# A graph-transformer block on one core: a PSUM bank, an input tile, maxima, relus and two squares change places

### Which function is being tuned?

```python
xn = layernorm(x)                                   # x: 625 x 768
# GNN: 12 heads = 3 layers x 4 heads, over 20625 edges (src -> dst)
x1 = relu(xn @ W_ah + b_ah)
for W, a_s, a_d, b in 3 layers:                     # all three read x1
    h = (x1 @ W).reshape(N, 4, 192)
    as_n, ad_n = (h * a_s).sum(-1), (h * a_d).sum(-1)
    e = leaky_relu(as_n[src] + ad_n[dst], 0.2)
    p = exp(e - segment_max(e, dst)[dst])
    alpha = p / (segment_sum(p, dst)[dst] + 1e-16)
    xs.append(relu(segment_sum(alpha * h[src], dst) + b))
gnn = relu(concat(xs) @ W_out + b_out)
# mix: q, k, v = xn @ w_qkv; q and k divided by their norms over the rows
mix = (per-channel products of q, k and v) @ w_proj + b_proj
x = x + gnn + mix
# FFN block: 12-head attention, global layernorm, top-2 of 8 experts, global layernorm
return x + ffn(layernorm(x))
```

### What does the change do?

- The bank of the step `bounds` is 4 or 5 instead of 6 or 7.
- The fifth input tile (`x_tile(4)` on VectorE, `normalize(4)` on ScalarE) comes after the relu of the second product `("ah", 1, 0)` instead of ahead of it.
- The last `countT` comes ahead of `asT`.
- The maxima of head 7 come on VectorE after the division of `agg` 1 instead of after `("mix", 3, 0)`.
- On ScalarE the relu of a `gT` step comes ahead of that step's softmax parts.
- The sums of squares of `("mix", 4, 1)` and `("mix", 5, 0)` are made at `agg` 4 and `agg` 8.

```diff
@@ -145,7 +145,7 @@
         banks[:] = which
 
     between |= {(0, 0): lambda: (x_step("biasT", width=1, where=[6, 7]), x_step("edgesT", width=1, where=[6, 7])),
-                (0, 1): lambda: (x_step("bounds", width=1, where=[6, 7]), x_step("xnT", 3, where=[2, 3])),
+                (0, 1): lambda: (x_step("bounds", width=1, where=[4, 5]), x_step("xnT", 3, where=[2, 3])),
                 (0, 2): lambda: x_step("xnT", 4, where=[6, 7]), (0, 3): lambda: use_banks(0, 1, 2, 3, 6, 7)}
     use_banks(0, 1, 4, 5)
     h_steps("ah", between)
@@ -163,8 +163,8 @@
             before_sums.append(psum.last[b])
         psum.last[b] = "heads"
     banks = [0, 1, 2, 3, 7]
+    x_step("countT", NT - 1)
     x_step("asT")
-    x_step("countT", NT - 1)
     fs = [("mix", f, part) for f in range(KC) for part in range(3)]
 
     def ft(n):
@@ -271,9 +271,10 @@
 
 
 MAX_AFTER = {("mix", 0, 0): (0,), ("mix", 0, 1): (1,), ("mix", 1, 0): (2,), ("mix", 1, 1): (3,),
-             ("mzT", 0): (4, 5), ("mix", 2, 2): (6,), ("mix", 3, 0): (7,),
+             ("mzT", 0): (4, 5), ("mix", 2, 2): (6,), ("agg", 1): (7,),
              ("wo", 0, 0, 1): (8,), ("wo", 0, 0, 3): (9,), ("agg", 5): (10,), ("wo", 0, 1, 2): (11,)}
 AS_ROW_AT = {2: (8, 9), 4: (10, 11)}
+SQUARE_AT = {("agg", 4): (4, 1), ("agg", 8): (5, 0)}
 SUMS_FIRST = {(4, 2): 7}
 MIXED_AT = {2: 3}
 MIX_AT = {1: 3, 4: 4, 10: 5}
@@ -1299,6 +1300,11 @@
                 wait_freed(act, key)
                 act.activation(hi, t, ACT.Copy).then_inc(hi_first, 1)
 
+            def square_sum(part):
+
+                act.activation(junk_a[:, :], (q_fm, k_fm)[part][:, :], ACT.Square, accum_out=mix_sum[:, 2 * part + 1:2 * part + 2]
+                               ).then_inc(mix_summed, 1)
+
             relus = [0]
             hs = 0
             def softmax_parts(parts):
@@ -1309,7 +1315,7 @@
                         softmax_finish()
 
             for si, (kind, name, args, n0, job) in enumerate(STEPS):
-                if si != FIRST_MIX + 1:
+                if si != FIRST_MIX + 1 and name != "gT":
                     softmax_parts(SOFT[si])
                 if kind in "FTH":
 
@@ -1318,8 +1324,6 @@
                 if (name, *args) == ("ah", 0, 0):
                     pump(2 - RING)
                     normalize(3, x_tm, x_tm)
-                elif (name, *args) == ("ah", 1, 0):
-                    normalize(4, x_tm, x_tm)
                 if name == "count":
                     j, = args
                     wait_filled(act, job)
@@ -1347,6 +1351,8 @@
                     wait_filled(act, job)
                     wait_freed(act, ("biasT",))
                     relu_parts(f1_hi[:, fo, 313 * half:313 * half + 313], ps[:, b + half:b + half + 313], bias_col[:, fo:fo + 1], job)
+                    if (fo, half) == (1, 0):
+                        normalize(4, x_tm, x_tm)
                 elif name == "h":
                     i = hs
                     hs += 1
@@ -1377,8 +1383,8 @@
                         v = halves(b)
                         free(act.activation(two(dst[:, :]), v, ACT.Identity, accum_out=mix_sum[:, 2 * part:2 * part + 1]), job)
                         wait_freed(act, job)
-                        act.activation(junk_a[:, :], dst[:, :], ACT.Square, accum_out=mix_sum[:, 2 * part + 1:2 * part + 2]
-                                       ).then_inc(mix_summed, 1)
+                        if args not in SQUARE_AT.values():
+                            square_sum(part)
                         if si == FIRST_MIX + 1:
                             softmax_parts(SOFT[si])
                 elif name == "gT":
@@ -1389,8 +1395,11 @@
                         wait_filled(act, ("wo", layer - 1, 1, NT - 1))
                     k0 = KC * (1 + layer) + k
                     relu_parts(f1_hi[:, k, 0:N], tsp(b), bias_col[:, k0:k0 + 1], job)
+                    softmax_parts(SOFT[si])
                 elif name == "agg":
                     j = args[0]
+                    if (name, *args) in SQUARE_AT:
+                        square_sum(SQUARE_AT[(name, *args)][1])
                     act.wait_ge(rden_ready, j + 1)
                     if j % 2 == 0 and j:
                         wait_filled(act, ("gT", (j - 1) // GH, ((j - 1) % GH) // 2, 2))
@@ -1739,9 +1748,9 @@
                         for i, op in enumerate((ALU.min, ALU.max)):
                             dve.tensor_reduce(e_ends[0:EP, i:i + 1], e_f[:, 1, :], AX_X, op).then_inc(edges_f, 1)
                         pump(RAW - RING)
-                    elif (fo, half) == (1, 0):
+                    relu_lo_part(f1_lo[:, fo, c], f1_hi[:, fo, c])
+                    if (fo, half) == (1, 0):
                         x_tile(4)
-                    relu_lo_part(f1_lo[:, fo, c], f1_hi[:, fo, c])
                 elif name == "gT":
                     layer, pr, c = args
                     k = 3 * pr + c
```

### What did one profiled run look like?

One profiled execution on the slowest core, in us unless ns is written; L12 is line 12 of the kernel. 1 busy time (PEld: TensorE's weight loads), 2 busy tenths in 40 slices (PEclk: granted clock), 3 DMA queues, 4 the chain that ended last, 5 costly groups with the idle time before them and its releaser, 6 DMA issues.

```text
span 1248.7 us, 20133 instructions
## 1 busy us (share of the span) xinstructions
PE 1192.5 (96%) x7847; PEld 1154.0 (92%) x7847; DVE 751.7 (60%) x1538; ACT 491.9 (39%) x761; POOL 163.6 (13%) x240
## 2 busy tenths in 40 slices
PE   6999999998999899999998979999999999999997
PEld 6877878998999899999997979999999999999996
DVE  5889885987587655477332467623652366236743
ACT  5422223257745736223123057413641365126510
POOL 3112222633211201013002010100000000000000
PEclk9999999998999899999999989999999999999998
DMA  6424434653532521723323343222222223222211
GB/s 157 114 70 117 105 83 129 183 164 104 131 102 65 147 79 52 227 68 102 88 61 127 114 125 91 77 76 77 75 77 77 73 68 88 72 69 76 66 37 62
DMA packets 142411, 121.06 MB, mean 97 GB/s; under 512 B 12208, under 2 KB 133172, under 8 KB 142322
## 3 DMA queue, kind: packets, MB, share of 16 engines
q1 hardware_dynamic: 125980, 79.60, 22.4%
q0 software_dynamic: 16016, 39.86, 11.7%
q10 hardware_dynamic: 326, 0.37, 0.1%
HBM read 106.74 MB, written 12.93 MB: 96 GB/s over the span
## 4 chain that ended last, share of the span: by engine, by line
PE 77%; DVE 10%; ACT 4%; issue 3%; DMA 3%; POOL 2%; DVEq 1%; SPq 0%; ACTq 0%; POOLq 0%
PE ps L929 50%; PE ps L940 17%; PE ps L1032 7%; PE ps L1066 1%; DVE oh_s L1622 1%; DVE w_lo L1501 1%; DVE junk L1578 1%; DVE prob L1559 1%; DMA o_scr<-o_fm 1%; DMA w_raw<-in_L_gnn_W_ah_dram 1%; PE ps L952 1%; DVE junk L1761 1%; PE ps L1126 1%; ACT prob L1278 1%; DMA rows<-mz_scr 1%
## 5 line engine op out<-in xcount | busy, mean ns | idle before, releaser
L929 PE MATMUL ps<-f_hi,w_hi 128*128 128x314 f32 x1008 | 246.2, 314 | 8.8 <-DVE w_lo L1892 5.6
L929 PE MATMUL ps<-f_hi,w_lo 128*128 128x314 f32 x1008 | 241.8, 310 | 0.0
L929 PE MATMUL ps<-f_lo,w_hi 128*128 128x314 f32 x1008 | 241.7, 309 | 0.0
L1501 DVE TENSOR_TENSOR w_lo<-w_raw,w_hi 128x768 fp32r<-128x768 f32 x185 | 177.8, 987 | 34.8 <-ACT w_hi L1252 34.3
L940 PE MATMUL ps<-w_hi,f_hi 128*125 128x384 f32 x540 | 186.1, 345 | 2.8 <-issue 1.6
L929 PEld LDWEIGHTS ps<-f_hi,w_hi 128*128 128x128 f32 x1008 | 174.6, 192 | 12.4 <-issue 9.8
L940 PE MATMUL ps<-w_lo,f_hi 128*125 128x384 f32 x540 | 182.4, 338 | 0.0
L940 PE MATMUL ps<-w_hi,f_lo 128*125 128x384 f32 x540 | 182.2, 337 | 0.0
L929 PEld LDWEIGHTS ps<-f_lo,w_hi 128*128 128x128 f32 x1008 | 174.2, 192 | 0.0
L929 PEld LDWEIGHTS ps<-f_hi,w_lo 128*128 128x128 f32 x1008 | 173.3, 191 | 0.0
L1454 ACT ACTIVATE w_hi<-w_raw 128x768 fp32r<-128x768 f32 x90 | 73.7, 841 | 167.8 <-PE ps L929 167.8
(11 more groups left out here) (257 smaller groups left out, 1527.0 us busy)
## 6 DMA issues: line engine op xcount, KB each, us to landing
w_raw<-in_L_ffn_proj_w_dram SPq DMA_DIRECT2D x48, 384.0 KB, 3.4
w_raw<-in_L_ffn_fc_w_dram SPq DMA_DIRECT2D x47, 384.0 KB, 3.6
w_raw<-in_L_ffn_W_w_dram SPq DMA_DIRECT2D x24, 384.0 KB, 3.6
rows<-mz_scr POOLq DMA_DIRECT2D x24, 312.5 KB, 5.3
w_raw<-in_L_gnn_W_dram SPq DMA_DIRECT2D x18, 384.0 KB, 4.4
w_raw<-in_L_mix_w_qkv_dram SPq DMA_DIRECT2D x18, 384.0 KB, 6.9
w_raw<-in_L_gnn_W_out_dram SPq DMA_DIRECT2D x18, 384.0 KB, 4.1
h_scr<-h_st POOLq DMA_DIRECT2D x30, 188.5 KB, 5.3
```

Source lines behind the costliest of these rows:

```text
L929: ins = pe.matmul(ps[:, b + o:b + o + HT], w, x[:, k, c0:c0 + HT], start=(k == 0 and i == 0), stop=(k == nk - 1 and i == 2))
L1501: return dve.tensor_tensor(w_lo[:, n_slot, :], w_raw[:, n_raw, :], w_hi[:, n_slot, :].bitcast(F32), ALU.subtract)
```

### How fast was the old version?

| | before |
|---|---|
| median of three runs | 1251.24 us (1251.14 to 1253.57) |
| profiled execution: its own time / its span | 1250.53 us / 1248.7 us |
| TensorE (PE) busy | 1192.5 us, 96% |
| VectorE (DVE) busy | 751.7 us, 60% |
| ScalarE (ACT) busy | 491.9 us, 39% |
| GpSimd (POOL) busy | 163.6 us, 13% |
| granted TensorE clock, mean | 0.984 |
| TensorE busy, and clock, from 15 to 45 us | 24.43 of 30 us, 0.94 |
| from 260 to 330 us | 61.43 of 70 us, 0.95 |
| from 330 to 420 us | 83.90 of 90 us, 0.96 |
| from 420 to 506 us | 84.73 of 86 us, 0.98 |

### Faster or slower?

The edit saved 0.72% of the run time.

The kernel after takes 1241.88 us (median of four runs, 1241.23 to 1243.55); the kernel before, on the same chip, 1251.19 us. The ratio is 0.9928, with a 95% interval of 0.9917 to 0.9940: 9.0 us faster (0.0072 x 1251.19). The profiled execution took 1241.69 us, with a span of 1239.8 us against 1248.7 us.

A forecast was written before the change was run, and what follows sets the result against it. TensorE, busy in 96% of the span, was taken to bound the kernel. Start 3.0, relus 3, maxima 1.5 and swapped transpose 0.5 sum to 8, about 7 after what later waits take back: 1244 us, range 1238 to 1250.

The forecast's parts named there:

- the likeliest case: Whole kernel: faster by over 0.2%, chance 0.74, against 0.17 within 0.2% and 0.09 slower by over 0.2%.
- only waits can be won: Whole kernel: TensorE is busy in 96% of the span, so only its waits can be won.
- Relus: Middle: relus of rows put ahead of softmax parts on ScalarE win back 3 of TensorE's 5.0 us of waits.
- Squares: Middle: the squares, twice ahead of a relu, go into idle time; no gain of their own in the sum.
- Start: Fifth input tile's transposes: bounds at about 26.4 instead of 29.35; 3.0 us booked, not the 4.6 of the wait.
- Maxima and swapped transpose: Middle: division some 4.5 us earlier, 1.5 us booked; swapped count transpose fills a wait on the last sums, 0.5 us.
- `t_fm` stays behind the same VectorE work: Middle: TensorE's 3.1 us of waits for VectorE's t_fm remain, so the turned-round maxima are booked at 1.5 us.
- The forecast's way to slower: Aggregations wait for last exponentials 0.7 to 1.4 us later; 1254 us if start's gain is lost; slower by over 0.2%: 0.09.

### Why was the prediction near, and where its terms were off?

The forecast of 1244 us (1238 to 1250) holds the measured 1241.88 us, and faster was the likeliest case. Of the gain, 7 us were forecast and 9.0 measured, divided otherwise: what was booked and not shown, and what came and was not booked, partly cancel. In so far the nearness is luck.

**The main cause** is what stands ahead of a relu in ScalarE's queue. The transposed rows of a `gT` step lie in a pair of PSUM banks until the relu has read them, and TensorE needs that pair for a later transpose. With the relus put ahead of the softmax parts and the two squares put off, and nothing else changed, the kernel before became 6.2 us faster (ratio 0.9950, 0.9935 to 0.9965); with only these two undone the kernel after kept 2.8 us of its 9.0 (0.9978, 0.9967 to 0.9990). TensorE's waits for a relu were 5.0 us before, 1.0 us after and 4.5 us with both undone.

The gain comes by two ways. The table is worked out from the four traces, from TensorE's start on the aggregation of head 1 to its start on the `wo` products behind `agg` 8; the granted clock has two levels here, full speed (2.4 GHz) and half (1.2 GHz).

| kernel | stretch, us | waits, us | products, us | at half the full clock, us |
|---|---|---|---|---|
| before | 157.7 | 12.9 | 144.8 | 17.1 |
| both parts alone, on before | 150.2 | 9.8 | 140.4 | 3.4 |
| the whole change | 150.7 | 9.4 | 141.2 | 6.8 |
| the whole change, both parts undone | 156.8 | 12.6 | 144.2 | 17.1 |

The waits give 3.4 us, and the same products, run faster, 3.6 us. Each span at half the clock begins during a wait of TensorE of 1.9 to 4.1 us or within 1.4 us behind it. Not every such wait is followed by one: in the kernel with both parts alone none follows the 1.94 us that end at 411.25.

**The step that failed: only waits can be won.** The forecast took TensorE's waits for all that there was to win and booked nothing for the clock. By the table the clock gave about half of the gain between 276 and 434 us.

**Relus: right mechanism, and the wait was sized well.** Booked were 3 of the 5.0 us of waits for a relu. With the whole change but for the squares, which stood in their old place, the wait was 2.2 us, so 2.8 us went. With the relus alone put back, 4.3 us of the gain were gone.

**Squares: booked at nothing, and that failed too.** "The squares go into idle time" saw where they went and not where they had been: each stood for about 0.8 us between an eviction and a relu that TensorE was waiting for. With them alone put back, the wait for a relu rose from 1.0 to 2.2 us and 2.1 us of the gain were gone by the ratios, with an interval that overlaps that of the whole change. How the 6.2 us divide between relus and squares was not settled.

**Start: near.** Forecast were bounds at 26.4 us and 3.0 us of gain. The bounds began at 25.66 instead of 29.35, but the first one-hot tile was begun at 33.74 instead of 36.43, 2.69 us earlier, and TensorE stood 2.05 us ahead at 276 us. With the start alone put back 3.3 us of the gain were gone, with an interval of 2.0 us either way, which holds both figures. Booking the 3.0 us of VectorE's row came nearer than the whole wait of 4.6 would have.

**Maxima and swapped transpose: booked 2.0, no gain shown.** With both put back the kernel took 1242.2 us, a ratio of 0.9930 (0.9917 to 0.9944) against 0.9928. The division was forecast some 4.5 us earlier. It came at 284.56 instead of 288.49, and of these 3.9 us about 2 are the start's: with the start put back and the maxima left behind the division it came at 286.53. The forecast's remark that `t_fm` stays behind the same VectorE work fits: the wait for it rose from 3.1 to 4.0 us. The swapped transpose did fill its wait, for the sums, by 0.6 us, and TensorE was 4.6 us ahead of before at 208 us, 2.0 of them by the start. It then waited 2.9 us, instead of 0.2, for the maxima's result, and half of the full clock, granted from 235.7 to 242.5 us, took the rest. The maxima's chain starts with the row of sums, and the swap left that row where it was (201.71 instead of 203.80, no more than the start's 2 us).

**The forecast's way to slower did not come.** It had the last exponentials of each head come later behind the relus, and the aggregations wait for them. With the relus and squares moved alone, TensorE's wait for the softmax tiles went from 1.8 to 1.4 us, with one new wait of 0.8 us. With the whole change it was 0.2 us, and with these two undone there was none. So there the relus cost 0.2 us with the whole change and at most 1.4 us alone, against the 4 us by which the wait for a relu fell.

### What carries over to other kernels?

In an in-order queue, put the read that frees a PSUM bank ahead of work that only touches SBUF, and look at what stands between the last eviction and that read: here two softmax parts and a square made a wait of 2.1 us in each of two places. Look at the granted clock behind the waits of a matmul-bound kernel too: the waits gave 3.4 us here and the clock 3.6. A gain on a bottleneck engine counts only if the chain it waits for next moves as well; if the other chain stays, as with the swapped transpose, the engine gives it back. And when a piece is put off into idle time, book what it held up at its old place.

### What did the runs show of the hardware?

A VectorE instruction on 5x2 elements took over five times as long beside one GpSimd instruction. From the timeline of after, 23.5 to 30 us:

```profile
27.85 1.13 POOL L727 TENSOR_SCALAR_AFFINE_SELECT wide<-wide 125x1126 f16<-125x1126 f16 x1
28.12 0.88 DVE L1703 TENSOR_SCALAR bsm<-bsm 5x2 f32<-5x2 f32 x1
```

It took 0.88 us, and 0.16 us in before, where the GpSimd instruction was over. The two end together, at 28.98 and 29.00 us; in the runs with the relus, the squares or both put back they end together again, at 29.59 and 29.59, 29.74 and 29.75, 29.13 and 29.14 us. This took 0.7 us of the start's 3.7. The Trainium skill ("SBUF — State Buffer", section "SBUF: two separate sides") says that VectorE, for some of its instructions, and GpSimd share a pair of ports by an exclusive lock: whichever instruction starts first has it to its end, and the other is blocked. These four traces agree in the time at which the two end; that the port is the cause was not tried by itself.

The other is the granted clock. TensorE's six transposes of an input tile took 0.86 us at 22.03 us of after and 1.48 us at 27.94, behind a wait of 2.45 us. The granted clock from 27.5 to 30.8 us was 0.50, the lower level, and the mean from 15 to 45 us 0.94. The Trainium skill ("TensorE: Matmul & The Clock Gate", section "What's actually happening") has two levels, 1.2 and 2.4 GHz, of which the lower one is the default and activity releases the higher; the two durations agree in kind. So a wait on TensorE can cost more than its own length: between 276 and 434 us of before the waits that went were 3.4 us, and the same products ran 3.6 us faster.
